# A fused LoRA projection and int4 gated MLP on one core: order of work at the changes of stage, and stores of the inner layer issued by ACT

## The chip, the cores and the metric

One core of a Trainium2 chip. The metric is the device time of one launch in microseconds, the median of several runs. All of it is one program with an instruction stream per engine: PE (matmul), DVE (vector), ACT (scalar), POOL and SP. SP only issues DMAs here; POOL only clears two buffers.

## The reference

x is 8 x 256 rows of 1024 features. A linear layer with a low-rank adapter chosen per batch entry feeds a gated MLP with an inner width of 2752, whose three weights are int4 with a scale and a zero point for each group of 64; x is added at the end.

```python
c = einsum('bti,oi->bto', x, W) + b + 2.0 * (x @ A[idx]) @ B[idx]
Wg, Wu, Wd = dequantize(gate), dequantize(up), dequantize(down)   # (code - zero) * scale
h = silu(c @ Wg.T) * (c @ Wu.T)
out = x + h @ Wd.T
```

All is fp32. The kernel keeps that precision by splitting each operand into a high part rounded to fp32r and the rest (high, low), and multiplying high x high, high x low and low x high: three matmuls for one.

## The kernel before

**Stages.** The 2048 rows are done in two halves (h = 0, 1) of 1024 rows, each half as two blocks (n = 0, 1) of 512. In a half, first c is made: 8 output tiles of 128 for block 0 and 8 for block 1, 16 "units" u of 24 matmuls and 2 for the adapter; units 0 and 1 of a block are interleaved with the adapter's first product. Then come 10 pairs of gate/up tiles and a shortened last pair. Then, after both halves, the down stage: 4 passes of 22 steps k over the inner width, with weights for the output half mh and the rows np_.

**Pairs.** A pair multiplies 2x2 blocks with seven products in place of eight (a Strassen-Winograd form): operands A11, S1, S2, A12, S3, S4, A22 from the weights (S1 to S4 are sums of weight blocks) and B11, T1, T2, B21, T3, B22, T4 from c, where B11 and B21 are the halves of c for block 0, B22 belongs to block 1 and T1, T2, T3, T4 are differences of them. Each product is done for g = 0, 1 (gate and up) with 12 matmuls. PSUM banks A, B, C, E collect them; bank B is seeded with a copy of A (`take_seed_b`) before S2's product, C with a copy of B (`take_seed_c`) before S3's, E is copied out (`take_e`), and `join` adds that copy. Gate values go through Silu into sg, DVE multiplies (`hidden_psum`, `hidden_joined`) into one of four buffers hf, and the result is stored to the DRAM tensor hsp (`store_h`, issued by SP after a wait on hf_done). The last pair has 11 products (X1 to X4, P1 to P7).

**Operands.** DVE dequantises (`weights`, three operations), adds (`sums`, `sum_s4`), ACT writes the high part (`round_op`, `round_unit`, `round_t`, all line 409), DVE the low part (`low_op`, `low_unit`, `low_t`, all line 681), into Wr, a ring of 5 slots; of these the units use three. c leaves PSUM through `evac` (ACT) and `low_c` (DVE); T1 and T2 are made per tile by `t_tile`, T3 and T4 by `t3_piece` and `t4_piece`, into T. In the down stage h comes back from hsp (`load_h`, three buffers, rounded three steps ahead), codes and scales by `load_down` (two buffers; the scale load t2f<-dsz repeats 4 rows over 128 partitions) and DVE dequantises eight steps ahead (`down_weights`). At the end of each pass DVE adds 8 banks to the residual (`evict`, called the exchange here), and SP stores them and loads the residual of the next pass.

**Order.** Every engine's order is written out by hand, with waits on counting semaphores. What stands behind a waiting instruction on its engine waits too. Semaphore numbers that matter: u_lo counts lowered units, c_lo lowered c or T tiles, t_hi and t_made the T tiles, o_lo lowered operands, p_mm products, scaled dequantised tiles, hf_done hidden tiles, h_out stores landed.

SP before the pairs goes: x, W tiles 2, 3, x of block 1, adapter A, W 4, x, W 5, x, adapter B (16 DMAs of 16 partitions), gate/up tiles 0, 1, then W 6 to 15. In the last pair of half 0 it loads W, the adapter and x of half 1, in half 1 the first down tiles and h, each behind the stores before it.

## Time and profile before

| | us |
|---|---|
| median of 3 runs | 1628.03 (1625.7 to 1629.33) |
| the profiled execution | 1624.17 |
| its span, first to last instruction | 1622.4 |
| PE busy in it | 1528.7 |
| DVE busy in it | 1032.5 |
| ACT busy in it | 492.7 |
| mean granted clock of PE | 0.974 |

Units 0 to 15 of half 0 lie at about 9 to 124 us, its pairs up to 567, half 1 up to 1118, the down stage from there on. A PE row with a bracket is the first matmul after a stop, with the length of the stop and what ended it. A granted clock of 1.00 is 2.4 GHz, 0.50 is 1.2 GHz. Times of rows are from the span's start.

### The profile page before, as it was taken

How to read it: one execution, taken by the hardware profiler on the slowest of the kernel's cores; microseconds unless marked ns; L12 is line 12 of the kernel's file. 1: busy time of each engine (PE TensorE's matmuls, PEld its weight loads, DVE VectorE, ACT ScalarE, POOL GpSimd, SP SyncE). 2: the span in 40 equal slices, each digit the busy share in tenths (PEclk: the TensorE clock that was granted, in tenths of full speed). 3: DMA queues.
4: the chain of work that ended last, by engine and by line, in shares of the span. 5: the costliest groups of instructions: out<-in, count | busy, mean ns of one | idle time of the engine just before them, and what ended most of it. 6: DMA issues, size and time to landing. Idle time of an engine off the chain costs nothing.

```text
span 1622.4 us, 16800 instructions
## 1 busy us (share of the span) xinstructions
PE 1528.7 (94%) x6686; PEld 1258.9 (78%) x6686; DVE 1032.5 (64%) x1138; ACT 492.7 (30%) x638; POOL 1.4 (0%) x6
## 2 busy tenths in 40 slices
PE   8896899999999899969999999997799999999998
PEld 6775688888888677748888888885688788888887
DVE  4388888788777235898787877855567574323222
ACT  4334233333333333233333333332232132221210
POOL 0000000000000000000000000000000000000000
PEclk9998999999999999989999999997899999999999
DMA  6520122222220462202222222132665663622631
GB/s 201 156 72 20 65 71 79 71 66 69 83 70 29 126 195 92 65 26 90 67 66 71 72 65 65 65 92 81 215 192 161 234 192 98 240 90 80 219 97 53
DMA packets 57918, 168.88 MB, mean 104 GB/s; under 512 B 7152, under 2 KB 8176, under 8 KB 56816
## 3 DMA queue, kind: packets, MB, share of 16 engines
q1 hardware_dynamic: 57840, 167.80, 31.7%
q8 instruction: 53, 0.87, 0.2%
q14 instruction: 25, 0.20, 0.0%
HBM read 136.84 MB, written 30.93 MB: 103 GB/s over the span
## 4 chain that ended last, share of the span: by engine, by line
PE 41%; DMA 9%; DVE 3%; SPq 1%; ACT 0%; issue 0%; DVEq 0%; ACTq 0%
PE ps L1113 7%; PE ps L1114 7%; PE ps L1115 7%; PE ps L1228 7%; PE ps L1231 7%; PE ps L1230 6%; DMA buf<-hsp 6%; DMA t2f<-dsz 3%; DVE Wr L681 1%; DVE buf L895 1%; DVE zz L915 0%; ACT Wr L409 0%; DVE buf L897 0%; DVE T L681 0%; DMA outT<-zz 0%
## 5 line engine op out<-in xcount | busy, mean ns | idle before, releaser
L1113 PE MATMUL ps<-T,Wr 128*128 128x512 f32 x1208 | 476.3, 394 | 47.7 <-ACT ps L409 27.0
L1114 PE MATMUL ps<-T,Wr 128*128 128x512 f32 x1208 | 474.9, 393 | 0.0
L1115 PE MATMUL ps<-T,Wr 128*128 128x512 f32 x1208 | 474.2, 393 | 0.0
L681 DVE TENSOR_TENSOR Wr<-buf,Wr 128x1024 fp32r<-128x1024 f32 (+2 forms) x244 | 290.3, 1192 | 256.5 <-ACT Wr L409 256.2
L409 ACT ACTIVATE Wr<-buf 128x1024 fp32r<-128x1024 f32 (+2 forms) x244 | 251.0, 1033 | 566.7 <-PE ps L1115 228.4
L1113 PEld LDWEIGHTS ps<-T,Wr 128*128 128x128 f32 x1208 | 229.9, 190 | 99.0 <-issue 39.0
L1228 PE MATMUL ps<-Wr,T 128*128 128x512 f32 x704 | 277.6, 394 | 19.5 <-DVE Wr L681 9.5
L1231 PE MATMUL ps<-Wr,T 128*128 128x512 f32 x704 | 276.3, 392 | 0.0
L1115 PEld LDWEIGHTS ps<-T,Wr 128*128 128x128 f32 x1208 | 229.8, 190 | 48.1
L1114 PEld LDWEIGHTS ps<-T,Wr 128*128 128x128 f32 x1208 | 229.9, 190 | 47.8
L1230 PE MATMUL ps<-Wr,T 128*128 128x512 f32 x672 | 264.0, 393 | 0.0
L1228 PEld LDWEIGHTS ps<-Wr,T 128*128 128x128 f32 x704 | 133.9, 190 | 50.0 <-DVE Wr L681 15.0
L1231 PEld LDWEIGHTS ps<-Wr,T 128*128 128x128 f32 x704 | 133.8, 190 | 28.3
L1230 PEld LDWEIGHTS ps<-Wr,T 128*128 128x128 f32 x672 | 127.9, 190 | 26.4
L1085 PE MATMUL ps<-T,Wr 128*128 128x512 f32 x256 | 102.7, 401 | 16.2 <-DVE Wr L681 16.2
L751 DVE TENSOR_TENSOR buf<-buf,sz 128x1024 f32<-128x1024 int32 (+1 forms) x88 | 105.7, 1201 | 3.1
L753 DVE TENSOR_TENSOR buf<-buf,sz 128x1024 f32<-128x1024 f32 (+1 forms) x88 | 105.6, 1200 | 3.0
L786 DVE TENSOR_TENSOR buf<-buf 128x1024 f32<-128x1024 f32 (+1 forms) x88 | 101.2, 1173 | 1.6
L1086 PE MATMUL ps<-T,Wr 128*128 128x512 f32 x256 | 101.8, 398 | 0.0
L1087 PE MATMUL ps<-T,Wr 128*128 128x512 f32 x256 | 101.4, 396 | 0.0
L409 ACT ACTIVATE ps<-ps 128x512 f32<-128x512 f32 x86 | 49.7, 581 | 136.3 <-PE ps L1115 136.3
L855 DVE TENSOR_TENSOR zz<-ps,zz 128x512 f32<-128x512 f32 x80 | 53.1, 685 | 40.4 <-PE ps L1115 40.4
(61 smaller groups left out, 853.6 us busy)
## 6 DMA issues: line engine op xcount, KB each, us to landing
buf<-hsp SPq DMA_DIRECT2D x84, 512.0 KB, 7.9
raw<-guq SPq DMA_DIRECT2D x44, 512.0 KB, 3.9
hsp<-zz SPq DMA_DIRECT2D x84, 256.0 KB, 2.4
zz<-wT SPq DMA_DIRECT2D x28, 512.0 KB, 3.7
t2f<-dsz SPq DMA_DIRECT2D x24, 512.0 KB
sz<-gusz SPq DMA_DIRECT2D x44, 256.0 KB, 4.4
zz<-xT SPq DMA_DIRECT2D x8, 1024.0 KB, 6.4
outT<-zz SPq DMA_DIRECT2D x16, 512.0 KB, 3.0
```

What stands on the lines that cost most here:

```text
L409: act.activation(dst, src, ACT.Copy).then_inc(done, 1)
L681: dve.tensor_tensor(dst, src, f(high), ALU.subtract).then_inc(done, 1)
L751: dve.tensor_tensor(shape(dst), shape(q), zeros, ALU.subtract).then_inc(centered, 1)
L753: dve.tensor_tensor(shape(dst), shape(dst), scales, ALU.mult).then_inc(scaled, 1)
L1085: pe.matmul(o, wh, xh, start=(k == 0), stop=False)
L1086: pe.matmul(o, wh, xl, start=False, stop=False)
L1113: pe.matmul(o, wh, th, start=(first and k == 0), stop=False, skip_group_check=True)
L1114: pe.matmul(o, wh, tl, start=False, stop=False, skip_group_check=True)
L1115: i = pe.matmul(o, wl, th, start=False, stop=(k == MB - 1), skip_group_check=True)
L1228: pe.matmul(o, wh, hh, start=(k == 0), stop=False)
L1230: pe.matmul(o, wh, hl, start=False, stop=False)
L1231: i = pe.matmul(o, wl, hh, start=False, stop=(k == KS - 1))
```

## The change

SP: adapter B becomes two loads with a repeated source; gate/up tiles 0 and 1 are loaded before adapter A of block 1; stores of hf leave SP; loads at the ends of the halves lose the stores before them; in half 1 the third and fourth down tiles are loaded before h; the residuals of pass 0 are loaded at steps 8 and 12 instead of before the stage. ACT: issues each store of hf two gates later, behind a wait for hf_done that it had already (three at the end of a half get a wait of their own); roundings of x and h at the ends of the halves come later. c: block 1 makes its tiles in the order 0, 4, 1, 5, 2, 6, 3, 7, T1 from the even ones, T2 from the odd ones as c less raw T1 (one operation instead of two). DVE: the first three dequantisations and the sums of pair 0 move into block 0's units (with a wait for x_lo), half of T3 and T4 into block 1's; joins of pair 0 come earlier. PE: pair 0 runs A12 before S2. The seeds of pair 0 wait for t_made instead of c_lo. The diff, cut; `place`, `product_at`, `op_no`, `t_raw`, `late_raw`, `round_late` hold the renumbering that goes with it:

```diff
...
+FIRST = (A11, S1, A12, S2, S3, S4, A22)
...
+TILES = (tuple(range(KT)), tuple(m for k in range(MB) for m in (k, k + MB)))
...
             def load_b(h, n):
                 for b in range(2):
-                    for r in range(0, P, R):
-                        sp.dma_start(t2f[r:r + R, b * D:(b + 1) * D], loraB[ds(adapters[h][n * 2 + b], 1), :, :]
-                                     .rearrange("s p n -> (s p) n")).then_inc(b_in, 16)
+                    sp.dma_start(t2f[:, b * D:(b + 1) * D], loraB[ds(adapters[h][n * 2 + b], 1), :, :]
+                                 .broadcast_to([P // R, R, D])).then_inc(b_in, 16)
...
                 load_x(h, 1, 1)
+                for t in range(2):
+                    sp.wait_ge(u_lo, unit(h, 0, t) + 1)
+                    load_gate_up(t, t)
                 sp.wait_ge(a_lo, h * 2 + 1)
                 load_a(h, 1)
...
-                for t in range(2):
-                    load_gate_up(t, t)
...
                 for j in range(PAIRS):
                     if j + 2 <= PAIRS:
                         next_loads(j + 2, 1)
-                    store_h(h, j, 0)
                     if j + 2 <= PAIRS:
                         next_loads(j + 2, 0)
-                    store_h(h, j, 1)
-                    store_h(h, j, 2)
                     if j == PAIRS - 1 and h == 0:
...
                         sp.wait_ge(scaled, PAIRS * 4 + 4)
...
                         sp.wait_ge(scaled, 2 * (PAIRS * 4 + 4))
                         load_down(0)
                         load_down(1)
-                    store_h(h, j, 3)
...
                 sp.wait_ge(o_lo, (h + 1) * HALF_OPS)
                 if h == 0:
                     for c in range(4):
                         load_x(1, 0, c)
                 else:
+                    for i in range(2):
+                        sp.wait_ge(d_scaled, down_tiles(i))
+                        load_down(i + 2)
                     for t in range(H_RAW):
                         load_h(t)
-                    sp.wait_ge(d_scaled, down_tiles(0))
-                    load_down(2)
-                for e in range(2):
-                    store_h(h, PAIRS, e)
-                if h == 1:
-                    sp.wait_ge(d_scaled, down_tiles(1))
-                    load_down(3)
-                for e in range(2, 4):
-                    store_h(h, PAIRS, e)
...
-            for n in range(2):
-                load_residual(0, n)
             for p in range(4):
                 for k in range(KS):
                     t = p * KS + k
+                    if p == 0 and k in (8, 12):
+                        load_residual(0, k // 12)
                     if t + H_RAW < 4 * KS:
...
+            def store_h(no):
...
+                b = (no - 1) % 4
+                act.dma_start(hsp[tile, 0:rows, (h * 2 + n) * NT:(h * 2 + n + 1) * NT], hf[b][0:rows, :])\
+                   .then_inc(h_out[b], 16)
             def to_sg(no):
                 if no > 2:
                     act.wait_ge(hf_done, no - 2)
+                    if (no - 1) % HALF_EVENTS > 1:
+                        store_h(no - 2)
                 return sg[no % 2]
...
-                    act.wait_ge(c_lo, (h + 1) * HALF_UNITS)
+                    act.wait_ge(t_made, (h + 1) * KT)
...
                 evac_lora(h, 1)
...
+                for i in range(KT):
+                    if KT + i + 2 < HALF_UNITS:
+                        round_unit(h, KT + i + 2)
+                    if i == 0:
+                        round_op(h, 0, A11)
+                    if i == KT - 2:
+                        round_op(h, 0, S1)
+                    if i % 2 == 1:
+                        evac(h, 1, i)
+                    if i == KT - 1:
+                        round_op(h, 0, A12)
+                    round_t(h, i)
+                round_op(h, 0, S2)
+                for g in range(2):
+                    take_seed_b(h, 0, g)
                 for q in range(2):
-                    round_t(h, KT + q, T3, q * D, (q + 1) * D, zz[:, 4 + 2 * q:6 + 2 * q, :].rearrange("p s n -> p (s n)"))
+                    round_late(h, T3, q)
+                round_op(h, 0, S3)
                 for j in range(PAIRS):
...
                     if j > 0:
                         gate_psum(h, j - 1, 3, BANK_C[0], 6)
                         round_op(h, j, 4)
-                    take_seed_b(h, j, 0)
-                    take_seed_b(h, j, 1)
+                    if j > 0:
+                        take_seed_b(h, j, 0)
+                        take_seed_b(h, j, 1)
                     round_op(h, j, 5)
                     if j == 0:
-                        for q in range(2):
-                            round_t(h, KT + 2 + q, T4, q * D, (q + 1) * D, t2f[:, q * D:(q + 1) * D])
+                        round_late(h, T4, 0)
                     take_e(h, j, 0)
                     take_e(h, j, 1)
                     round_op(h, j, 6)
+                    if j == 0:
+                        gate_psum(h, j, 0, BANK_A[0], 3)
                     take_seed_c(h, j, 0)
                     take_seed_c(h, j, 1)
+                    if j == 0:
+                        round_late(h, T4, 1)
                     if j + 1 < PAIRS:
                         round_op(h, j + 1, 0)
-                        gate_psum(h, j, 0, BANK_A[0], 3)
+                        if j > 0:
+                            gate_psum(h, j, 0, BANK_A[0], 3)
                         round_op(h, j + 1, 1)
                         round_op(h, j + 1, 2)
                         gate_joined(h, j, 1, j * 4 + 1)
...
                     round_a(1, 0)
                 else:
                     round_wd(0)
+                    round_wd(1)
                 take_e(h, PAIRS, 0, "P5")
-                if h == 0:
-                    act.wait_ge(p_mm, last(0, "X3"))
-                    round_x(1, 0, 0)
-                    round_x(1, 0, 1)
-                else:
-                    round_wd(1)
-                    round_h(0)
+                if h == 1:
+                    round_wd(2)
                 take_seed_c(h, PAIRS, 0, "P6")
-                if h == 0:
-                    round_x(1, 0, 2)
-                    round_x(1, 0, 3)
-                else:
-                    round_wd(2)
+                if h == 1:
                     round_wd(3)
                 gate_mixed(h, 0, "X2")
                 act.wait_ge(p_mm, last(h, "P2"))
                 gate(ps[:, BANK_A[0], :], 3, es[1])
                 if h == 0:
+                    round_x(1, 0, 0)
                     round_unit(1, 0)
-                else:
+                    round_x(1, 0, 1)
+                else:
+                    round_h(0)
+                    round_wd(4)
                     round_h(1)
-                    round_wd(4)
                     round_wd(5)
                 gate_mixed(h, 1, "X4")
+                if h == 0:
+                    round_x(1, 0, 2)
+                    round_x(1, 0, 3)
                 act.wait_ge(joined, (h + 1) * (PAIRS * 4 + 2))
                 gate(tt[1], 2, to_sg(event(h, PAIRS, 2)))
                 if h == 0:
...
                 else:
                     round_h(2)
                     round_wd(6)
+                for e in range(1, 4):
+                    act.wait_ge(hf_done, event(h, PAIRS, e))
+                    store_h(event(h, PAIRS, e))
...
+            def make_t1(h, i):
+                k, dst = i // 2, t_raw(i)
+                q0, q1 = k * NT, (k + 1) * NT
+                dve.wait_ge(c_mm, unit(h, 1, i) + 1)
+                if k > 1:
+                    dve.wait_ge(t_made, h * KT + 2 * (k - 2) + 2)
+                    dve.wait_ge(c_lo, unit(h, 1, 2 * (k - 2)) + 1)
+                dve.scalar_tensor_tensor(dst, ps[:, COND_BANKS[i % 4], :], bcol[:, k:k + 1], f(t_part(B11, 0, q0, q1)),
                                          op0=ALU.add, op1=ALU.subtract).then_inc(t_half, 1)
+                dve.wait_ge(t_half, h * MB + k + 1)
+                dve.tensor_tensor(dst, dst, f(t_part(B11, 1, q0, q1)), ALU.subtract).then_inc(t_made, 1)
+            def make_t2(h, i):
+                k = i // 2
+                dve.wait_ge(c_mm, unit(h, 1, i) + 1)
+                dve.wait_ge(t_made, h * KT + i)
+                dve.scalar_tensor_tensor(t_raw(i), ps[:, COND_BANKS[i % 4], :], bcol[:, MB + k:MB + k + 1], t_raw(i - 1),
+                                         op0=ALU.add, op1=ALU.subtract).then_inc(t_made, 1)
+            def low_t(h, i):
+                k = i // 2
+                s = (T1, T2)[i % 2]
+                dve.wait_ge(t_hi, h * KT + i + 1)
+                low(t_part(s, 1, k * NT, (k + 1) * NT), t_raw(i), t_part(s, 0, k * NT, (k + 1) * NT), c_lo)
+            def make_t3(h, q):
+                dst, t2 = late_raw(T3, q), late_raw(T4, q)
+                q0, q1 = q * D, (q + 1) * D
+                dve.wait_ge(t_made, h * KT + 4 * (q + 1))
+                dve.tensor_tensor(dst, t2, f(t_part(B11, 0, q0, q1)), ALU.subtract).then_inc(late_half, 1)
+                dve.wait_ge(late_half, h * 4 + 2 * q + 1)
+                dve.tensor_tensor(dst, dst, f(t_part(B11, 1, q0, q1)), ALU.subtract).then_inc(late_made, 1)
...
+                elif j == 0:
+                    dve.wait_ge(x_lo, h * 8 + 4)
...
+                else:
+                    dve.wait_ge(o_lo, HALVES * HALF_OPS)
...
+                    if m in (2, 4, 5):
+                        weights(h, 0, (2, 4, 5).index(m))
                     if m == 5:
                         low_a(h, 1)
                     if m == 6:
                         low_b(h, 1)
+                    if m == KT - 1:
+                        sums(h, 0)
                 low_lora(h, 1)
...
+                for i in range(KT):
+                    if KT + i + 2 < HALF_UNITS:
+                        low_unit(h, KT + i + 2)
+                    if i == 0:
+                        low_op(h, 0, A11)
+                    if i > 0:
+                        low_t(h, i - 1)
+                    if i == 3:
+                        weights(h, 0, 3)
+                    elif i == MB:
+                        make_t3(h, 0)
+                    elif i == MB + 1:
+                        make_t4(h, 0)
+                    elif i == KT - 2:
+                        low_op(h, 0, S1)
+                    elif i == KT - 1:
+                        low_op(h, 0, A12)
+                        sum_s4(h, 0)
+                    if i % 2 == 0:
+                        make_t1(h, i)
                     else:
...
-                low_op(h, 0, 3)
-                sum_s4(h, 0)
-                low_op(h, 0, 4)
-                t3_piece(h, 0)
-                t3_piece(h, 1)
+                        low_c(h, 1, i, False)
+                        make_t2(h, i)
+                low_t(h, KT - 1)
+                low_op(h, 0, S2)
+                make_t3(h, 1)
                 for q in range(2):
-                    low_t(h, KT + q, T3, q * D, (q + 1) * D, zz[:, 4 + 2 * q:6 + 2 * q, :].rearrange("p s n -> p (s n)"), late_lo)
+                    low_late(h, T3, q)
+                low_op(h, 0, S3)
+                make_t4(h, 1)
                 for j in range(PAIRS):
                     if j > 0:
                         hidden_psum(h, j - 1, 3, BANK_C[1], 6)
...
                     else:
                         last_weights(h, 0)
                         last_weights(h, 1)
-                    if j == 0:
-                        t4_piece(h, 0)
-                        t4_piece(h, 1)
                     low_op(h, j, 5)
                     if j == 0:
-                        for q in range(2):
-                            low_t(h, KT + 2 + q, T4, q * D, (q + 1) * D, t2f[:, q * D:(q + 1) * D], late_lo)
+                        low_late(h, T4, 0)
                     if j + 1 < PAIRS:
                         weights(h, j + 1, 1)
+                        if j == 0:
+                            low_late(h, T4, 1)
                         low_op(h, j, 6)
+                        if j == 0:
+                            hidden_psum(h, j, 0, BANK_A[1], 3)
+                            join(h, j, 1)
                         weights(h, j + 1, 2)
                         sums(h, j + 1)
                         low_op(h, j + 1, 0)
-                        hidden_psum(h, j, 0, BANK_A[1], 3)
+                        if j > 0:
+                            hidden_psum(h, j, 0, BANK_A[1], 3)
                         low_op(h, j + 1, 1)
                         weights(h, j + 1, 3)
-                        join(h, j, 1)
+                        if j > 0:
+                            join(h, j, 1)
                         low_op(h, j + 1, 2)
                         hidden_joined(h, j, 1)
                         join(h, j, 2)
...
                 low_op(h, PAIRS, A22)
                 if h == 0:
                     low_a(1, 0)
-                    for c in range(4):
-                        low_x(1, 0, c)
                 else:
                     down_weights(0)
                     down_weights(1)
-                    for w in range(2):
+                    for w in range(4):
                         low_wd(w)
-                        down_weights(w + 2)
-                    low_h(0)
+                        if w < 3:
+                            down_weights(w + 2)
                 hidden_mixed(h, 0)
                 if h == 0:
+                    low_x(1, 0, 0)
                     low_unit(1, 0)
-                else:
-                    for w in range(2, 4):
-                        low_wd(w)
-                        down_weights(w + 2)
+                    low_x(1, 0, 1)
+                else:
+                    low_h(0)
+                    down_weights(5)
+                    low_wd(4)
+                join_last(h, BANK_C[0], "P7", tt[0], joined)
+                if h == 1:
+                    down_weights(6)
+                hidden_mixed(h, 1)
+                if h == 1:
                     low_h(1)
-                join_last(h, BANK_C[0], "P7", tt[0], joined)
-                hidden_mixed(h, 1)
+                if h == 0:
+                    low_x(1, 0, 2)
+                    low_x(1, 0, 3)
                 join_last(h, BANK_B[0], "P3", tt[1], joined)
-                if h == 1:
-                    low_wd(4)
-                    down_weights(6)
...
                 for j in range(PAIRS):
-                    for s in range(OPS):
-                        q = j * OPS + s
-                        slot = OP_SLOT[q % RING]
+                    for at, s in enumerate(FIRST if j == 0 else range(OPS)):
...
+                            elif s == A12 and j == 0:
+                                pe.wait_ge(seed_b, h * (PAIRS * 2 + 2) + g + 1)
...
```

## Rows read from the trace of the kernel before

**Rows 1.** The page, part 1: engine, busy us, share of the span, instructions.

```profile
PE 1528.7 (94%) x6686; PEld 1258.9 (78%) x6686; DVE 1032.5 (64%) x1138; ACT 492.7 (30%) x638; POOL 1.4 (0%) x6
```

**Rows 2.** Waits of PE, whole span: line <- releaser: us in total, times, longest.

```profile
PE ps L1113 <- ACT ps L409: 27.0, 3, 10.4
...
PE ps L1113 <- DVE zz L855: 11.8, 2, 6.0
...
PE ps L1228 <- DVE zz L836: 6.1, 2, 3.1
```

**Rows 3.** Timeline of PE: start, us, what, [idle before <- releaser].

```profile
59.86 0.56 PE L1085 MATMUL ps<-T,Wr 128*128 128x512 f32 x1 [4.99 <-DVE Wr L681]
...
118.69 0.47 PE L1085 MATMUL ps<-T,Wr 128*128 128x512 f32 x1 [1.39 <-DVE Wr L681]
...
124.49 0.40 PE L1113 MATMUL ps<-T,Wr 128*128 128x512 f32 x1
...
132.37 0.50 PE L1113 MATMUL ps<-T,Wr 128*128 128x512 f32 x1 [2.25 <-DVE Wr L681]
...
148.54 0.76 PE L1113 MATMUL ps<-T,Wr 128*128 128x512 f32 x1 [10.44 <-ACT ps L409]
...
178.26 0.76 PE L1113 MATMUL ps<-T,Wr 128*128 128x512 f32 x1 [5.95 <-DVE zz L855]
...
554.10 0.80 PE L1113 MATMUL ps<-T,Wr 128*128 128x512 f32 x1 [6.13 <-ACT ps L409]
...
612.23 0.77 PE L1085 MATMUL ps<-T,Wr 128*128 128x512 f32 x1 [6.95 <-DVE Wr L681]
...
1113.31 0.76 PE L1113 MATMUL ps<-T,Wr 128*128 128x512 f32 x1 [4.37 <-DVE zz L874]
...
1153.85 0.80 PE L1228 MATMUL ps<-Wr,T 128*128 128x512 f32 x1 [9.27 <-DVE Wr L681]
...
1261.92 0.76 PE L1228 MATMUL ps<-Wr,T 128*128 128x512 f32 x1 [3.73 <-DVE zz L915]
```

**Rows 4.** Windows behind four stops: us, busy of each engine, PEclk, DMA share, GB/s.

```profile
59.86:63.51 3.65, 3.65 (x9) 2.87 (x10) 3.65 (x5) 2.00 (x5) 0.00 (x0) 0.53 0.51 144
148.54:152.26 3.72, 3.72 (x9) 2.95 (x10) 3.65 (x5) 1.31 (x2) 0.00 (x0) 0.50 0.00 0
178.26:182.98 4.72, 4.72 (x11) 3.75 (x12) 4.72 (x7) 2.10 (x3) 0.00 (x0) 0.50 0.67 222
1153.85:1159.20 5.35, 5.35 (x13) 4.19 (x14) 4.09 (x6) 0.00 (x0) 0.00 (x0) 0.50 0.72 196
```

**Rows 5.** Timeline of SP, its DMA issues, at four places.

```profile
41.17 7.31 SPq L231 DMA_DIRECT2D t2f<-loraB  x16
...
50.93 54.41 SPq L221 DMA_DIRECT2D zz<-wT  x10
...
1079.29 0.43 SPq L256 DMA_DIRECT2D raw<-dq  x1
...
1132.91 0.81 SPq L361 DMA_DIRECT2D zz<-xT  x2
```

**Rows 6.** Timeline of DVE, second c pass of half 0.

```profile
94.52 1.23 DVE L751 TENSOR_TENSOR buf<-buf,sz 128x1024 f32<-128x1024 int32 x1
...
113.19 3.61 DVE L786 TENSOR_TENSOR buf<-buf 128x1024 f32<-128x1024 f32 x3
```

**Rows 7.** Timeline of ACT, last pair of half 0.

```profile
553.46 0.58 ACT L409 ACTIVATE ps<-ps 128x512 f32<-128x512 f32 x1
```

**Rows 8.** Windows in pass 0 of the down stage, columns as in rows 4.

```profile
1136.00:1140.00 4.00, 4.00 (x19) 3.30 (x18) 0.00 (x0) 0.00 (x0) 0.00 (x0) 1.00 1.01 419
1180.00:1183.00 3.00, 3.00 (x14) 2.46 (x14) 2.52 (x3) 2.67 (x4) 0.00 (x0) 1.00 0.26 96
```

**Rows 9.** DMA of 1134 to 1258 us: busy tenths of 16 engines in 40 slices.

```profile
DMA  9999424765664773673773685722733672783832
```

**Rows 10.** The chain that ended last, 1110 to 1135: start, us, what.

```profile
1115.15 8.10 DMA t2f<-dsz
```

167 lines of the change are left out of this document (71 added, 96 removed).

## Prediction

> **What bounds the kernel now.** I read the page first: TensorE is busy for 94% of the span [rows 1], so only its idle time and its half-clock time can be won, and no other engine's share matters as such. The waits of PE come next, because they say who ends each stop: few stops, all long, and none of them in the pairs 1 to 9 of either half [rows 2]. The timeline of PE then gives each stop its place [rows 3], and the windows behind the stops show what each costs after it is over: the granted clock is 0.5 there (1.2 GHz instead of 2.4) for 3.65 to 5.35 us more, so a long stop costs half of that on top [rows 4]. Stops of 1.39 and 2.25 us have no such tail. In half 1 the stops of half 0 repeat within 0.1 us (the 10.4 and 6.0 us ones are counted in rows 2), so one half's rows stand for both. Last I read the queues behind each releaser: SP [rows 5], DVE [rows 6], ACT [rows 7] and the DMA engines [rows 8 to 10].
>
> **Part 1: loads during the first c pass (n=0).** Unit 6 of half 0 waits 4.99 us and runs 3.65 us at half clock: 4.99 + 1.8 = 6.8 us [rows 3, 4]. Its W tile is issued at 50.93, behind 16 issues for lora B (7.31 us from 41.17) and four for gate/up [rows 5]. The change makes lora B two issues (as two others on SP: under 1 us) and moves gate/up ahead, so the W tile leaves at about 42.5 instead of 50.93. With even 7 us to land it is there by 49.5, rounded and lowered (1.1 + 1.2 us) by 52, before the 54.9 at which PE wants it. Half 1: 6.95 + about 2 = 9.0 us [rows 3]. The new shape of the lora B load is not in the trace: 1 MB takes 2.5 us at the 419 GB/s of all engines and 10 us at the 96 GB/s at which a broadcast of four rows runs [rows 8]. I take some 5 us, between them; at 10 us the W tile behind it would land at about 54.5 and 2 us of each stop would come back (low end of the gain: 4 us less in all).
> By the Trainium skill (DMA: Bandwidth & Descriptors, Why a DMA increments its semaphore by 16 and not by 1) a copy runs on as many engines, up to 16, as divide the slowest dimension of both its patterns; that would make it 8 for the new lora B load, and about 5 us as an estimate. The same rule gives 4 for the scale loads, with which the share of 0.26 agrees [rows 8].
>
> **Part 2: what moves into that pass.** Three dequantisations (0.69 + 1.23 + 1.23, about 3.15 us each) and the three sums (3.61 us) go from the second c pass to the first [rows 6]: 13 us of DVE in each half. A unit takes PE 5.7 us (118.69 to 124.49, less the 0.1 between them [rows 3]); DVE's worst step becomes lower W 1.2 + lower c 0.75 + lower x 1.2 + 3.15 = 6.3 us. Units are lowered two ahead, so 0.6 us too much in one step is paid back in the next: nothing. The added wait on x being lowered is long over when DVE comes to it. Nothing else queues behind it.
>
> **Part 3: second c pass and pair 0.** Before, DVE's backlog shows as 0.24 + 1.39 us at units 14 and 15 and 2.25 us at S1, then 10.44 us for the copy that seeds bank B, which ACT holds behind both T3 roundings, and 5.95 us at A22 for the join, which DVE holds behind weights, sums and two lowerings [rows 3]. From A11's start at 124.49 to the next pair's start: 178.26 + 5.45 (24 matmuls of 0.227) + 4.72/2 = 186.1.
> After, step by step on the same clock. DVE per c tile: lower W 1.2, lower T 0.65, then T1 (two 0.7) or lower c and T2 (two 0.7): 3.3 us, plus 3.15 or 2.4 or 1.2 once in a step. Carried from 88.1 (end of the first two units) with ACT's handovers, DVE lowers unit 14 at 110.1 (wanted 110.9) and unit 15 at 117.4 (wanted 116.5): a stop of 0.9 us is left. Unit 15 ends at 123.1; A11 to 128.6, S1 to 134.0 (its last T1 piece is lowered at 127.3). T2's last tile is made at 132.0, so ACT's seeds stand at 134.1 and 134.6 and A12, which now runs third, starts at 134.1; S2 at 139.6 (T2 lowered at 133.4), S3 at 145.0 (T3 lowered at 139.5), S4 at 150.4. DVE then has T3 half, two lowerings, S3, T4 half, two dequantisations, S4, two T4 lowerings, A22, the hidden product and the join: from 134.8 to 155.7, so A22 starts at 155.9 without a stop and ends at 161.4. Then weights (3.15), sums (3.6) and the lowering of A11 (1.2) end at 163.5: a new stop of 2.1 us. 186.1 - 163.5 = 22.6 us. From the unit 14 and 15 stops alone to all but 0: between 10 and 25 us, and 22.6 is nearest to the rows, since every piece has a duration of its own. Slack is below 1 us in three places (unit 15, A12, A22), so 2 us may be missing in each half. I take 22.5 us a half, 45 for both.
>
> **Part 4: from half 0 to half 1.** The stop of 6.13 us is ACT's copy at 553.46, behind roundings of x that had not landed [rows 3, 7]. In the new order the copy comes first (ready at 542.6, which is 554.10 - 6.13 less two products; wanted at 548.0) and the x roundings behind the gate of P2 at 548.6; x is lowered at 551 to 558 and PE wants it at 559. 6.13 + 2.0 (half clock) = 8.1 us. The next to be late is W tile 2 of half 1, with about 1.5 us to spare.
>
> **Part 5: stores from ACT.** 88 stores leave SP, where their waits held up loads: the down loads go out at 1079.29 only because a store before them waited [rows 5]. The wait they need stands on ACT already (it guards sg), so none is added. An issue takes SP 0.33 us; ACT is busy for 30%, and its copies are wanted 7.6 us after they are ready (three products of 2.72, less 0.58). Cost on the path: 0; even 1 us each would be covered. A store's row on ACT does not exist; bounds are 0 and a few us in all at the two stage ends, where ACT's queue is full.
> Against this part speaks the Trainium skill (DMA: Bandwidth & Descriptors, Rules for kernel authors): DMAs spread over issuing engines get no more bandwidth, only issue time is saved. By it alone this part gives next to nothing. The trace shows the loss elsewhere, in loads held behind a waiting store [rows 5].
>
> **Part 6: the start of the down stage.** Before: stops of 4.37, 3.12 and 3.03 (6.1 together), and 9.27 us, with some 8 us of half clock behind them (2.7 behind the last) [rows 2 to 4]; after that none until the exchange of pass 0, 3.73 us at 1261.92. After: the scale loads 0 and 1 go at 1060.6 (scaled) instead of 1079.29, so the join of P7 is done at 1107.3, P4 starts at 1108.9 without a stop, its product is stored by 1119.5 (gated at 1116.9 behind the DVE work of the down weights, 2.4 to land by the page's median), and the next h load leaves at 1119.9, ahead of the 2 MB of residuals, instead of at 1133.7 behind them. But the step k=3 also waits for scale tile 4, which lands 8.10 us or more after its issue [rows 10]. By the old spacing (h lands at 1124.5, scales 8.3 us later) h(3) is lowered at 1135.9; PE wants it at 1128.5. So a stop of 7.4 us stays.
> From there I go by the DMA. Between the bursts of h, the share is 0.26 at 96 GB/s [rows 8], that of four of 16 engines, which the broadcast scale loads keep busy without a break from 1134 to 1258: no slice there is below 2 tenths [rows 9]. This chain, not PE, sets the end of pass 0 (DVE's exchange begins at 1261.1, PE was through at 1258.2). Its work is the same, 2 MB of residuals included (4.9 us at 419 GB/s); it starts 13.1 us earlier (1119.9 + 0.7 against 1133.7). So the exchange moves from 1261.9 to 1248.8, though PE could be there at 1240: 13.1 us won, and a stop of about 8 us where 3.7 was. If the chain is not the bound, up to 20 us. The later passes stay.
>
> **Sum.** 6.8 + 9.0 + 45 + 8.1 + 13.1 = 82 us. The profiled execution took 1624.2 us (span 1622.4), 3.9 below the median of 1628.0. 1624.2 - 82 = 1542, and with those 3.9: 1546.
>
> **Rivals.** (a) DVE is late after all: the 13 us that moved into the first pass come back as waits of units, 13 us and 2 of clock in each half: 1546 + 30 = 1576. For it: slack under 1 us in three places; against it: DVE idles over 2 us at several steps of that pass. (b) The four engines are not what sets pass 0: then the exchange follows PE, 8 us sooner, and part of the 2.1 and 0.9 us stops goes too: 1535. Against it: no window in 1134 to 1258 below a quarter of the engines. (c) Slower: the stores hold ACT. A seed has 7.6 us of room; PE stops once a store holds ACT's queue for more than that, and from 7.6 + 82/20 = 11.7 us in each of the 20 pairs the gain is gone; at 13 us the time is 1546 + 20 x 5.4 = 1654. For it nothing but the missing row; against it 0.33 us an issue. (d) It does not do what it says in the c pass: the stops of units 6 stay, because lora B and gate/up, issued as one block, fill the engines ahead of the W tile: 1546 + 16 = 1562.
>
> **How the numbers follow.** Forecast 0.58, (a) 0.17, (b) 0.12, (c) 0.03, (d) 0.06; 0.04 for several new waits that leave no measurable change or less. The range goes from 1530, a little below (b), to 1580, a little above (a); forecast, (a), (b) and (d) lie in it. Within 0.2% (about 3 us, what a measurement of this kernel can tell from no change) 0.02, slower 0.03, faster 0.95.
>
> **What would show it.** Right: no stop at unit 6; one of under 2 us at unit 15; A12 right behind S1 at full clock; no wait of PE for the seeding copies; 2 us at the first product of pair 1; 7 us at k=3; the exchange of pass 0 at 8 us. Wrong: stops of units in the first c pass (a); an exchange that follows PE at once (b); pairs 1 to 9 longer than 38.2 us each (c).

## The result and the profile after

The changed kernel takes 1571.14 us (median of 4 runs, 1570.97 to 1578.51) beside 1628.41 for the kernel before: a ratio of 0.9662 [0.9632, 0.9692], 3.4% faster. The profiled execution took 1570.97 us with a span of 1569.2, so 53.2 us went away in it (57.3 by the medians), not 82. The mean granted clock of PE is 0.986 (0.974 before).

The page of the changed kernel, part 1, beside [rows 1]:

```profile
PE 1518.3 (97%) x6686; PEld 1252.5 (80%) x6686; DVE 1024.6 (65%) x1130; ACT 492.3 (31%) x638; POOL 1.4 (0%) x6
```

PE does the same 6686 matmuls. Its waits, beside [rows 2] (total us, times, longest):

```profile
PE ps L1159 <- DVE Wr L714: 10.8, 6, 6.1
PE ps L1303 <- DVE Wr L714: 7.4, 2, 5.7
PE ps L1303 <- DVE zz L976: 7.0, 1, 7.0
PE ps L1166 <- DVE lh L737: 6.5, 1, 6.5
...
PE ps L1187 <- DVE Wr L714: 4.0, 2, 2.0
PE ps L1187 <- DVE zz L933: 3.5, 1, 3.5
PE ps L1187 <- DVE zz L914: 1.6, 2, 0.8
```

No wait for a seeding copy of ACT is left. New is L1166, the adapter's second product, and units (L1159) still wait in the first c pass. The timeline of PE places them, beside [rows 3]:

```profile
36.98 1.20 PE L1166 MATMUL ps<-lh,Wr 128*128 128x256 f32 x4 [6.47 <-DVE lh L737]
...
66.40 0.47 PE L1159 MATMUL ps<-T,Wr 128*128 128x512 f32 x1 [2.84 <-DVE Wr L714]
...
124.03 0.47 PE L1159 MATMUL ps<-T,Wr 128*128 128x512 f32 x1 [0.64 <-DVE Wr L714]
...
170.26 0.50 PE L1187 MATMUL ps<-T,Wr 128*128 128x512 f32 x1 [2.00 <-DVE Wr L714]
...
589.22 0.77 PE L1159 MATMUL ps<-T,Wr 128*128 128x512 f32 x1 [6.06 <-DVE Wr L714]
...
646.84 0.47 PE L1159 MATMUL ps<-T,Wr 128*128 128x512 f32 x1 [0.63 <-DVE Wr L714]
...
693.07 0.50 PE L1187 MATMUL ps<-T,Wr 128*128 128x512 f32 x1 [1.97 <-DVE Wr L714]
...
1067.93 0.77 PE L1187 MATMUL ps<-T,Wr 128*128 128x512 f32 x1 [3.53 <-DVE zz L933]
...
1095.83 0.80 PE L1303 MATMUL ps<-Wr,T 128*128 128x512 f32 x1 [5.71 <-DVE Wr L714]
...
1176.52 0.50 PE L1303 MATMUL ps<-Wr,T 128*128 128x512 f32 x1 [1.67 <-DVE Wr L714]
...
1209.16 0.77 PE L1303 MATMUL ps<-Wr,T 128*128 128x512 f32 x1 [6.96 <-DVE zz L976]
```

Six of the eleven stand where the prediction put one: 0.64 and 0.63 at unit 15, 2.00 and 1.97 at the first product of pair 1, 5.71 at k=3, 6.96 at the exchange. The two stops ahead of 70 us and the one of 6.06 us at unit 6 of half 1 are the failure. The 3.53 us at P4 and the 1.67 us in pass 0 were not predicted either. To see what each stage gave, I lay the same places of the two timelines side by side. "Gain" is what the stage up to that place became shorter (before minus after, less the same at the place above); the last column is the variant brep below.

| place | before | after | gain | predicted | gain of brep |
|---|---|---|---|---|---|
| unit 15, half 0 | 118.69 | 124.03 | -5.3 | 8.1 | 8.7 |
| A11 of pair 1, half 0 | 186.1 | 170.26 | 21.2 | 21.2 | 21.2 |
| unit 15, half 1 | 671.44 | 646.84 | 8.8 | 18.4 | 15.7 |
| P4 of the last pair | 1113.31 | 1067.93 | 20.8 | 25.6 | 21.0 |
| exchange of pass 0 | 1261.92 | 1209.16 | 7.4 | 8.7 | 5.1 |
| end of the span | 1622.4 | 1569.2 | 0.4 | 0 | 0.0 |
| sum | | | 53.2 | 82 | 71.7 |

(186.1 is the start worked out in Part 3; the predicted column is that of the six parts, laid on the same places.) Pair 0 came out to 0.1 us. Of the 28.8 us that are missing, 23.0 lie in the first and third row, around the c passes.

**What is late there.** Timeline of ACT in the changed kernel, the roundings that wait for adapter B and for W tile 6 of half 0 and half 1:

```profile
31.84 1.91 ACT L412 ACTIVATE Wr<-t2f 128x2048 fp32r<-128x2048 f32 x1 [10.73 <-DMA t2f<-loraB]
...
63.94 1.06 ACT L412 ACTIVATE Wr<-zz 128x1024 fp32r<-128x1024 f32 x1 [10.11 <-DMA zz<-wT]
```

The same view of the kernel before:

```profile
25.44 1.92 ACT L409 ACTIVATE Wr<-t2f 128x2048 fp32r<-128x2048 f32 x1 [2.99 <-DMA t2f<-loraB]
...
57.40 1.06 ACT L409 ACTIVATE Wr<-zz 128x1024 fp32r<-128x1024 f32 x1 [12.25 <-DMA zz<-wT]
```

SP in the changed kernel, the two issues of adapter B and the W tile behind them:

```profile
14.50 1.55 SPq L255 DMA_DIRECT2D t2f<-loraB  x2
...
49.85 1.39 SPq L255 DMA_DIRECT2D t2f<-loraB  x2
...
51.29 0.46 SPq L246 DMA_DIRECT2D zz<-wT  x1
```

Sixteen issues have become two (for block 1, 1.39 us instead of 7.31 [rows 5]), yet adapter B of block 0 lands 6.4 us later than before, and W tile 6, issued 0.4 us later than before rather than 8 us sooner, lands 6.5 us later. The windows of 20 to 28 us, when adapter B is on its way, tell why (last three columns: granted clock, DMA share, GB/s). Changed kernel:

```profile
20.00:28.00 8.00, 8.00 (x46) 6.80 (x45) 1.77 (x2) 1.06 (x1) 0.00 (x0) 1.00 1.03 170
...
60.00:63.00 3.00, 3.00 (x15) 2.49 (x14) 0.00 (x0) 0.00 (x0) 0.00 (x0) 1.00 0.50 145
```

Kernel before:

```profile
20.00:28.00 8.00, 8.00 (x46) 6.82 (x45) 2.59 (x3) 3.60 (x4) 0.00 (x0) 1.00 1.03 299
```

Both show all 16 engines at work from 20 to 28 us; they move 299 GB/s before and 170 after. From 60 to 63 us, 10 us after adapter B of block 1 was issued, only half of the engines are still at work (share 0.50). W tile 6, issued behind it, is rounded at 63.94; which of the two loads the packets of that window belong to, the view doesn't tell.

### The profile page after: what moved, and what is told of

Its sections match the earlier page's. It is cut to its first block and busy times, and to the rows that moved or that the text cites. A ratio compares the mean times of both kernels' runs of the same rounds, so it can differ in the third digit from the quotient of the medians.

```text
span 1569.2 us, 16702 instructions
## 1 busy us (share of the span) xinstructions
PE 1518.3 (97%) x6686; PEld 1252.5 (80%) x6686; DVE 1024.6 (65%) x1130; ACT 492.3 (31%) x638; POOL 1.4 (0%) x6
## 5 line engine op out<-in xcount | busy, mean ns | idle before, releaser
L1187 PEld LDWEIGHTS ps<-T,Wr 128*128 128x128 f32 x1208 | 227.3, 188 | 58.9 <-issue 6.9
L1189 PEld LDWEIGHTS ps<-T,Wr 128*128 128x128 f32 x1208 | 227.3, 188 | 47.2
L1188 PEld LDWEIGHTS ps<-T,Wr 128*128 128x128 f32 x1208 | 227.3, 188 | 47.1
L1159 PE MATMUL ps<-T,Wr 128*128 128x512 f32 x256 | 103.7, 405 | 10.9 <-DVE Wr L714 10.8
```

What stands on the lines that cost most here:

```text
L1159: pe.matmul(o, wh, xh, start=(k == 0), stop=False)
L1187: pe.matmul(o, wh, th, start=(first and k == 0), stop=False, skip_group_check=True)
L1188: pe.matmul(o, wh, tl, start=False, stop=False, skip_group_check=True)
L1189: i = pe.matmul(o, wl, th, start=False, stop=(k == MB - 1), skip_group_check=True)
```

## The experiments

All variants below start from the changed kernel unless they say otherwise. The kernel before took 1625.3, 1627.7 and 1626.9 us beside the three groups of runs; each ratio is against its own.

**b16: the sixteen copies again.** In the changed kernel, adapter B alone is loaded as before.

```diff
-                    sp.dma_start(t2f[:, b * D:(b + 1) * D], loraB[ds(adapters[h][n * 2 + b], 1), :, :]
-                                 .broadcast_to([P // R, R, D])).then_inc(b_in, 16)
+                    for r in range(0, P, R):
+                        sp.dma_start(t2f[r:r + R, b * D:(b + 1) * D], loraB[ds(adapters[h][n * 2 + b], 1), :, :]
+                                     .rearrange("s p n -> (s p) n")).then_inc(b_in, 16)
```

> The changed kernel with the old load of lora B: 16 copies of 16 partitions per load in place of two broadcast ones; all else as changed. Theory (the broadcast load is what the first c pass lost to: several engines read the same rows at once): the stop of 6.47 us at the adapter's second product (36.98) is gone, the stop of 2.84 us at a unit near 66 shrinks below 1 us although SP is busy for 7.3 us with issues, that of 6.06 us in half 1 below 2 us; time about 1571 - 20 = 1551. Rival (the gate/up loads, now ahead, fill the engines): the stops stay within 1.5 us of what they were, time 1566 to 1575.

Measured: 1562.03 us (1557.71 to 1564.68), ratio 0.9603 [0.9575, 0.9630]: 9 us faster than the change, where I had expected 20. The adapter is rounded at 25.39, the stop at 36.98 is gone, those of unit 6 are 1.74 and 3.61 (expected: below 1 and below 2). So the edit that was meant to save issues cost time. What b16 keeps of the stops of unit 6 fits the issuing of 16 copies ahead of the W tile: it leaves at 50.34, behind 7.32 us of issues. But the copies are also slower than a plain load, 295 GB/s from 20 to 28 us beside 407 in brep below; the two were not separated.

**before_bcast: that edit alone, in the kernel before.** The diff is the reverse of the one above.

> The kernel before with the two broadcast copies for lora B alone. Theory: a stop of 5 to 7 us appears at the adapter's second product (30.6), with some 3 us of half clock; the stops at unit 6 stay at 5 and 7 us or grow, since the slow load is still ahead of the W tile: 1628 + 8 to + 15. Rival (broadcast is harmless, the gate/up loads did it): 1628 or some 5 us less, as SP issues less.

Measured: 1641.61 us (1639.97 to 1642.30), ratio 1.0098 [1.0073, 1.0122], 16 us slower than before (8 to 15 expected). Its PE has the same stops as the changed kernel, on top of its own:

```profile
36.82 1.20 PE L1091 MATMUL ps<-lh,Wr 128*128 128x256 f32 x4 [5.85 <-DVE lh L703]
...
70.88 0.77 PE L1084 MATMUL ps<-T,Wr 128*128 128x512 f32 x1 [8.72 <-DVE Wr L680]
...
627.04 0.77 PE L1084 MATMUL ps<-T,Wr 128*128 128x512 f32 x1 [8.21 <-DVE Wr L680]
```

8.72 and 8.21 where 4.99 and 6.95 stood [rows 3]. One edit out of the whole diff, alone, has the sign opposite to the sum.

**bdist: the same shape from other rows.** Issues, bytes, groups of 16 partitions and destination stay; the eight groups read the 16 rows of eight different slots of the table instead of eight times the same 16 rows, so the adapter's product is computed with other data than the reference's.

```diff
-                    sp.dma_start(t2f[:, b * D:(b + 1) * D], loraB[ds(adapters[h][n * 2 + b], 1), :, :]
-                                 .broadcast_to([P // R, R, D])).then_inc(b_in, 16)
+                    sp.dma_start(t2f[:, b * D:(b + 1) * D], loraB[8 * b:8 * b + 8, :, :]).then_inc(b_in, 16)
```

> The changed kernel, with lora B read from eight different slots of the table (wrong data, same shape: 8 groups of 16 rows, so that no two groups read the same row) in place of eight times the same 16 rows. If the same rows read by many engines at once are the cause, packets take about 0.15 us instead of 0.36, both copies land some 5 us after the ones before them, and the stop at 36.98 is below 1 us. If the number of engines (8 of 16) is the cause, packets stay as slow as before for the load or the load takes as long, and the stop stays at 5 us or more.

Measured: 1548.61 us in one run, 22.5 below the changed kernel. The window of 20 to 28 us in bdist:

```profile
20.00:28.00 8.00, 8.00 (x47) 6.89 (x46) 4.33 (x4) 4.68 (x9) 0.00 (x0) 0.97 1.03 411
```

and the rounding of adapter B in its timeline of ACT:

```profile
22.21 1.92 ACT L411 ACTIVATE Wr<-t2f 128x2048 fp32r<-128x2048 f32 x1 [1.50 <-DMA t2f<-loraB]
```

411 GB/s instead of 170, landed 9.6 us earlier, none of the three stops left. This is the run that decides, though it was made once: neither the shape of the load, nor its bytes, nor the number of issues differ, only which rows are read. (That the number of engines is the same follows from the shape; no row shows it.) In the DMA records of the same 8 us, the packets of 4 KB take 0.39 us (median of 332) in the changed kernel and 0.16 us (median of 772) here; in the changed kernel 19 in 20 take over 0.31. With 19 of 20 packets slow and all 16 engines at work, the slow ones can't be adapter B's alone: by the share of 0.50 above it is on 8 engines, and the other loads' packets are slowed with it. Rival (d) of the prediction, gate/up filling the engines ahead of the W tile, falls with it: that block is as large here.

**brep: adapter B held eight times in DRAM.** What one would ship: the table is laid out with its 16 rows repeated to 128, and the load is a plain copy.

```diff
-                                 .broadcast_to([P // R, R, D])).then_inc(b_in, 16)
+                                 .rearrange("s p n -> (s p) n")).then_inc(b_in, 16)
+    loraB = np.tile(loraB, (1, P // R, 1))
```

> The changed kernel, with lora B laid out eight times in DRAM, so that each load is one plain copy of 128 different rows: two issues, 16 engines, no row read twice. Theory: none of the three stops of the first c pass is over 1 us; time 1571 - 22 = 1549, the same as with 16 copies or up to 4 us less. Rival (gate/up ahead): stops stay, 1566 to 1575.

Measured: 1553.71 us (1548.60 to 1559.81), ratio 0.9565 [0.9526, 0.9603]; adapter rounded at 22.54, 407 GB/s, 17.4 us faster than the change by the medians. W tile 6 of half 0 now leaves at 41.54:

```profile
41.54 15.49 SPq L246 DMA_DIRECT2D zz<-wT  x4
```

No stop of the first c pass is left in half 0, and the one in half 1 is 0.19 us. The longest that are left are those of the prediction, P4's and one of 2.08 us in pass 0; of those that come in both halves half 0's are shown:

```profile
110.01 0.47 PE L1159 MATMUL ps<-T,Wr 128*128 128x512 f32 x1 [0.62 <-DVE Wr L714]
...
156.23 0.60 PE L1187 MATMUL ps<-T,Wr 128*128 128x512 f32 x1 [1.99 <-DVE Wr L714]
...
1046.73 0.47 PE L1187 MATMUL ps<-T,Wr 128*128 128x512 f32 x1 [3.37 <-DVE zz L933]
...
1074.76 0.79 PE L1303 MATMUL ps<-Wr,T 128*128 128x512 f32 x1 [5.93 <-DVE Wr L714]
...
1190.26 0.76 PE L1303 MATMUL ps<-Wr,T 128*128 128x512 f32 x1 [7.26 <-DVE zz L976]
```

**brep_sz16: the scales of the down stage four times in DRAM, too.** Their load repeats 4 rows over 128 partitions; the outermost dimension becomes 16.

```diff
-                             dsz[mh, kp, :, :].unsqueeze(1).broadcast_to([4, P // 4, D])).then_inc(d_in[t], 16)
+                             dsz[mh, kp, :, :].unsqueeze(1).broadcast_to([16, P // 16, D])).then_inc(d_in[t], 16)
+    dsz = np.repeat(dsz, 4, axis=2)
```

> The kernel of the run brep (lora B laid out eight times in DRAM), and the four rows of each scale load laid out four times, so that its slowest dimension is 16 instead of 4; bytes and order unchanged. Theory (four engines that carry the scale loads set the start and pass 0 of the down stage): a scale load alone takes 2 to 3 us instead of 8, the share falls to 0 between bursts, the stop at k=3 (5.9) falls below 2 us, the one at the exchange of pass 0 (7.3) below 1 us, the one before P4 (3.4) goes; 1554 - 25 = 1529. Rival (latency of the loop of loads and waits, or HBM, sets it): the exchange stop stays over 4 us, 1554 - 0 to 8.

Measured: 1530.24 us (1529.11 to 1532.69), ratio 0.9409 [0.9394, 0.9425], 23.5 us below brep. The DMA of 1081 to 1205 us, busy tenths in 40 slices, in the changed kernel:

```profile
DMA  6962287486389878227899834442752583665732
```

and in brep_sz16:

```profile
DMA  9799999999999956807843740001999999993955
```

In the first no slice is below 2 tenths (as in [rows 9]): four engines never pause. In the second the queues run dry, and scale tiles land 5.6 us after their issue. PE has left in that stage:

```profile
1053.71 0.50 PE L1303 MATMUL ps<-Wr,T 128*128 128x512 f32 x1 [2.00 <-DVE zz L895]
...
1067.90 0.50 PE L1303 MATMUL ps<-Wr,T 128*128 128x512 f32 x1 [0.73 <-DVE Wr L714]
```

P4 and the exchange are without a stop, k=3 has 0.73 instead of 5.93. Part 6 named the right resource as the bound of pass 0, and its removal shows its price. Here the Trainium skill (DMA: Bandwidth & Descriptors, Rules for kernel authors) says that an outermost dimension of fewer than 16 confines the whole DMA to at most as many engines; the windows agree for the scale load, whose outermost dimension is 4 (96 GB/s at a share of 0.26 in [rows 8]).

**brep_spst: the stores back on SP.** In brep, SP waits for hf_done and issues the stores, as before the change; ACT issues none. Only the four stores of the last pair of half 1 are not at their old places: they stand behind the loads of down tiles 2 and 3 and of h, not among them.

```diff
+            def store_h(h, j, e):
...
+                sp.wait_ge(hf_done, no + 1)
+                sp.dma_start(hsp[tile, 0:rows, (h * 2 + n) * NT:(h * 2 + n + 1) * NT], hf[no % 4][0:rows, :])\
+                    .then_inc(h_out[no % 4], 16)
...
-                        store_h(no - 2)
+                        pass
```

> The kernel of the run brep with the stores of h issued by SP again, at the places they had in the kernel before; all else as changed. Theory: pairs 1 to 9 keep their pace (no stop there), but the down loads leave some 18 us later, behind waiting stores, so a stop of 5 to 9 us more comes at the end of half 1, and the W loads of half 1 some us later: 1554 + 8 to + 18. Rival (the place of the stores is worth nothing, only bandwidth counts): 1554 within 3.

Measured: 1555.74 us (1554.56 to 1557.96), ratio 0.9562 [0.9546, 0.9578] beside brep's 0.9565 [0.9526, 0.9603]: the two can't be told apart. The 8 to 18 us that I had expected are excluded, an effect of up to some 6 us isn't, as brep's own runs lie 11 us apart. The down loads do leave 18.8 us later (1013.73 for 994.95). In the profiled executions P4's stop grows to 7.30 from 3.37 and k=3's to 6.45, and the span is 4.1 us longer. SP's row in this variant, four stores in one wait:

```profile
1038.60 22.12 SPq L273 DMA_DIRECT2D hsp<-zz  x4
...
1062.89 0.32 SPq L293 DMA_DIRECT2D buf<-hsp  x1
```

The next load of h stands behind them, as the prediction said of such a wait; the place of the stores alone is worth 2.0 us by the medians and 4.1 by the profiled spans, both within the scatter.

**wback: dequantisation and sums back in the second pass.** brep with the three dequantisations and the sums of pair 0 at their old steps. The fourth dequantisation moves two steps with them, and A11's operand is made two tiles later. The diff, cut:

```diff
-                    if m in (2, 4, 5):
-                        weights(h, 0, (2, 4, 5).index(m))
-                    if m == KT - 1:
-                        sums(h, 0)
...
+                    if i in (1, 2, 3):
+                        weights(h, 0, i - 1)
```

> The kernel of the run brep with the first three dequantisations and the sums of pair 0 back in the second c pass (13 us of DVE in each half), A11's operand made two tiles later; all else as changed. If DVE's backlog in that pass is what made the old stops, units 13 to 15 and pair 0 stop again for 4 to 10 us in each half: 1554 + 8 to + 20. If the new order of tiles and of the seeds alone removed them, less than 3 us in all.

Measured: 1579.46 us (1577.34 to 1581.57), ratio 0.9707 [0.9685, 0.9729], 25.8 us over brep and more than I had expected. Its units of the second pass, half 0:

```profile
93.06 0.47 PE L1157 MATMUL ps<-T,Wr 128*128 128x512 f32 x1 [0.81 <-DVE Wr L714]
...
102.17 0.77 PE L1157 MATMUL ps<-T,Wr 128*128 128x512 f32 x1 [3.16 <-DVE Wr L714]
...
110.09 0.47 PE L1157 MATMUL ps<-T,Wr 128*128 128x512 f32 x1 [0.60 <-DVE Wr L714]
...
120.87 0.77 PE L1157 MATMUL ps<-T,Wr 128*128 128x512 f32 x1 [4.83 <-DVE Wr L714]
...
140.76 0.47 PE L1185 MATMUL ps<-T,Wr 128*128 128x512 f32 x1 [0.82 <-ACT ps L412]
```

Units 12 to 15 all wait. These are 10.2 us of stops in half 0, with half clock behind the two longest (granted clock 0.61 and 0.50), and 10.4 at the same places of half 1. The first product of pair 1 starts 14.0 us later than in brep in half 0, and 14.6 more in half 1 (1.7 of it in the first pass). So Part 2, at which I put nothing, carries more than half of the 22.5 us a half that I gave to Part 3. The rest of Part 3 (order of tiles, seeds, joins) stays with Part 2 undone; of it only the order of two products was tried alone, in the next run.

**natural: A12 behind S2 again.** brep with pair 0 in the order A11, S1, S2, A12.

> The kernel of the run brep with pair 0 in the order A11, S1, S2, A12 again, the operands of S2 and A12 changing places on ACT and DVE too. By the schedule of the prediction T2 is lowered 0.6 us before S1 ends, so A12 ahead of S2 is worth nothing: 0 to 1 us of stop in each half, 1554 within 3. If the order of products carries the gain, a stop of over 3 us appears before S2 in each half.

Measured: 1552.88 us in one run, span 1551.1 (brep 1552.55 and 1550.7 in its profiled run). No stop stands before S2, and pair 1 waits 2.18 instead of 1.99. Once the second pass has room, the exchanged order of products is worth nothing that this one run shows.

**before_pat: both layouts in the kernel before.** Adapter B eight times and the scales four times in DRAM, no other edit.

> The kernel before with nothing but the two layouts in DRAM (lora B eight times, scale rows four times) and two issues per load of lora B. By the rows of before: the stops at unit 6 (5.0 and 7.0 with half clock, 16 us together) and at the x roundings (8 us) go, since SP issues 7 us less ahead of them, and the down stage gains 15 to 22 us, as its scale loads take 2 to 3 us; pair 0 keeps its stops of 10.4 and 6 us. 1628 - 44 = 1584 (1578 to 1592). The remainder to brep_sz16 (1530), some 54 us, is then what the order of work is worth. Rival: the order of work at the ends of stages is needed for those stops too; then 1600 or more.

Measured: 1588.01 us (1587.46 to 1589.73), ratio 0.9765 [0.9750, 0.9780], 38.9 us faster. The seeds and the join of pair 0 still stop PE:

```profile
144.92 0.77 PE L1112 MATMUL ps<-T,Wr 128*128 128x512 f32 x1 [8.95 <-ACT ps L408]
...
174.64 0.76 PE L1112 MATMUL ps<-T,Wr 128*128 128x512 f32 x1 [5.78 <-DVE zz L854]
```

In half 1 the same two are 10.40 and 6.10 us. The stops at unit 6 shrink to 2.15 and 2.32 us and don't go. On these layouts the order of work is worth 1588.0 - 1530.2 = 57.8 us. The layouts are worth 38.9 us on the old order. On the new order they have to be taken from b16, which like the kernel before has sixteen copies: 1562.0 - 1530.2 = 31.8 us. So the two overlap by some 7 us, about as much as the runs of b16 differ; from the changed kernel itself it would be 40.9, but that counts the loss by the broadcast as a merit of the layout.

**best and best2: further steps on brep_sz16.** best lowers A11 of pair 1 ahead of the third dequantisation of pair 0 and the sums; best2 also loads the first x and W before the adapter's indices are read, and runs unit 0 before the adapter's first product.

```diff
+                    if j == 1:
+                        dve.wait_ge(summed, h * (PAIRS * 4 + 4) + j * 4 + 3)
...
-                        low_op(h, j + 1, 0)
+                        if j > 0:
+                            low_op(h, j + 1, 0)
```

> The kernel of the run brep_sz16, and in pair 0 DVE lowers A11 of pair 1 before the third dequantisation and the sums instead of after them. The stop of 2.0 us at the first product of pair 1 goes in each half, nothing else moves: 1530 - 4 = 1526. Rival: the sums, now 1.2 us later, hold S1 and the stop returns there: 1529.

> As best, and at the very start x and W tile 1 are loaded before SP reads the adapter numbers (9 us of reading), and PE does all of unit 0 before the adapter's first product. The stop of 5.1 us at 15.66 shrinks to 1 to 2 us and the half clock behind it goes: 1526 - 5 = 1521. Rival: the adapter load still arrives at 14.5 and its later rounding holds lh, so that the adapter's second product stops 2 to 4 us: 1524 to 1526.

Measured: best 1531.53 (1530.54 to 1532.95), ratio 0.9416 [0.9403, 0.9428]; best2 1530.50 (1526.82 to 1533.61), ratio 0.9412 [0.9398, 0.9426]. Neither differs from brep_sz16's 0.9409, and both miss what I had expected (1526 and 1521). The 2.0 us went elsewhere; PE in best:

```profile
166.67 0.47 PE L1191 MATMUL ps<-T,Wr 128*128 128x512 f32 x1 [0.80 <-ACT ps L412]
...
190.78 0.47 PE L1191 MATMUL ps<-T,Wr 128*128 128x512 f32 x1 [2.11 <-DVE zz L916]
```

0.80 for a seed and 2.11 for the join, instead of 2.00 at A11. In best2 the stop at the start fell to 2.76 us (at 18.02) from 5.09 in brep_sz16, which the median doesn't show above the scatter.

## Why the prediction was right and wrong

**Part 1 failed, and it is the step that carries the miss.** The failed step is "I take some 5 us, between them" for the load of adapter B: in this kernel the two copies land about 17 us after their issue at 14.50 (rounded at 31.84), and they slow the packets of the other loads as well. Both my bounds (2.5 us at full rate, 10 us on four engines) assumed that a load costs what its engines and bytes cost. bdist has the same shape and bytes and is 22.5 us faster. The effects: a stop of 6.47 us with half clock around it at the adapter's product, 2.84 instead of none at unit 6, 6.06 instead of none in half 1. The W tile's time follows from it: it leaves at 51.29, not at 42.5, and without that load at 41.54 (brep). The table gives -5.3 us where 8.1 were predicted, and 8.8 where 18.4 were; brep, without that load, gives 8.7 and 15.7. So 14.0 + 6.9 = 20.9 of the missing 28.8 us are this term.

I named the stops' return as rival (d), but with another mechanism (gate/up as one block) and for unit 6 alone: 16 us, where the price was 21 with the adapter's own stop. The measured 1571 lies in the range of 1530 to 1580 because that reached up to rival (a) at 1576. As (a)'s cause is absent, that is luck; the forecast of 1546 itself is 25 us off.

**Part 2** was rightly put at nothing as a cost: no unit of the first pass waits for DVE once adapter B is there in time (brep). wback shows that it is at the same time worth 25.8 us, together with the two small moves of that run. That was the error here: a move priced by its cost alone.

**Part 3 was right**, step by step: 0.64 at unit 15 (0.9 predicted), 2.00 at pair 1 (2.1), no stop at A12, S2 and A22, and 21.2 us between the two places. What natural adds: the exchange of A12 and S2, on which my account leaned, isn't needed for it.

**Part 4** was right in kind: no stop is left where 6.13 us stood. The row that holds it is 2.7 us short even in brep (15.7 for 18.4), with one new stop of 0.19 us. Most of that sits behind the 2.0 us stop of pair 1, which lies in the same row of the table. In brep it has a tail at half clock in half 0 (us, busy of each engine, clock, DMA share, GB/s):

```profile
156.23:159.60 3.37, 3.37 (x8) 2.60 (x9) 3.30 (x4) 0.00 (x0) 0.00 (x0) 0.54 0.00 0
```

Eight matmuls where fifteen run at full clock cost some 1.6 us. The same stop has no tail in half 1 (granted clock 1.00), nor in the changed kernel in either half. So the prediction's reading that stops of 1.39 and 2.25 us have no tail held in the kernel before and is no rule; best taken as part of the scatter.

**Part 5** was right that ACT's stores cost nothing; nor do they gain anything beyond the scatter (brep_spst). Rival (c) falls: pairs 1 to 9 did not become longer: from A11 of pair 1 to P4 in half 1 it is 374.9 us with 4.4 of stops, against 374.5 with 4.4 before.

**Part 6 was right in its bound and wrong on the wait at P4.** k=3 has 5.71 us (7.4 predicted) and the exchange 6.96 (8 predicted), and brep_sz16 takes nearly all of both away, so pass 0 is indeed held by the four engines of the scale loads, and rival (b) falls. P4, put at no stop, has 3.53, as [rows 3] had 4.37, because its join stands on DVE behind the lowering of h(0), which waits for ACT's rounding and that for the load. Timeline of ACT, then of DVE:

```profile
1062.47 1.06 ACT L412 ACTIVATE Wr<-buf 128x1024 fp32r<-128x1024 f32 x1 [5.59 <-DMA buf<-hsp]
```

```profile
1063.56 1.23 DVE L714 TENSOR_TENSOR Wr<-buf,Wr 128x1024 fp32r<-128x1024 f32 x1 [7.65 <-ACT Wr L412]
...
1067.10 0.68 DVE L933 TENSOR_TENSOR zz<-ps,zz 128x512 f32<-128x512 f32 x1
```

The loads of h go out at 1050.09, right behind a scale load at 1049.49, and the first takes 12 us to be there. On the clock of the kernel before (44.5 us later at this place) P4's join ends at 1112.3; I had it done at 1107.3. brep_sz16, where the scale loads spread over 16 engines, has no stop at P4. In sum P4 and the exchange miss 4.8 + 1.3 us.

**Rival (a)** falls: where the first pass stops, it is for adapter B and for a W tile, and not for DVE.

The predicted 1546 lies between the changed kernel (1571) and brep_sz16 (1530), and is 8 us below brep.

## What to carry to other kernels

Before you merge many small loads of a repeated block into one broadcast, ask how many engines will read the same DRAM rows at once and what else is in the queues. Here a copy laid out repeatedly in DRAM took 0.87 us of issues and was 17 us faster than the broadcast and 8 us faster than sixteen copies, while the broadcast cost 16 us in the kernel before. When a stage is bound by DMA, look for a share that rests at a plain fraction such as 4 of 16, and put a dimension of 16 outermost. Price an edit that "only moves" work by what the stage it leaves gains: here the move at which I put nothing carried more than half of the largest term.

## What the runs showed of the hardware

- A load of eight groups that read the same 16 rows of DRAM slows the whole set of queues: 170 GB/s at a DMA share of 1.03 in the window of 20 to 28 us, against 411 with eight distinct blocks (bdist) and 407 with a plain copy (brep). Packets of 4 KB took 0.39 us against 0.16. In before_bcast it is 182 GB/s against 299. What in the memory does it is not shown, nor how it depends on the number of engines or on the other loads; only that the rows that are read decide.
- A DMA share of 1.03 went with 170 GB/s and with 411, so the share alone says nothing of the rate: the GB/s column has to be read beside it.
- A repeated load whose outermost dimension is 4 ran at 96 GB/s and a share of 0.26, that of four of 16 engines; with 16 it lands in 5.6 us (8.10 for one such load in [rows 10]), and the kernel became 23.5 us shorter with it.
- A stop of 2.0 us at the same place was followed by half clock in one execution and by full clock in another (0.54 in brep and 1.00 in the changed kernel, half 0).
- Issuing a store took ACT 0.33 us (median of 88, the longest 1.05), without a measurable effect on a kernel whose ACT is busy for 31%.
